# Seven of the 38 weight tiles of an attention step written by GpSimd instead of VectorE

## The diff under test

GpSimd gets a block of its own in this stage and writes the last 7 (`BY_POOL`) of the 38 weight matrices, all of the destination side, with the same `tensor_scalar`; VectorE writes 16 instead of 23. GpSimd waits for the weights of the step and for the sums of the step before, as VectorE does. TensorE waits for GpSimd's counter in those 7 tiles, VectorE waits for it before it overwrites the places of the destination side, and TensorE's piece ahead of the second group of look-ups (`MIDDLE_TILES`) has 12 tiles instead of 14.

```diff
-        BY_DVE = 2 * CAP - BY_ACT
+        BY_POOL = CAP * 2 // 5
+        BY_DVE = 2 * CAP - BY_ACT - BY_POOL
         EARLY = min(6, BY_ACT - 1)
-        MIDDLE_TILES = min(14, BY_DVE - 1)
+        MIDDLE_TILES = min(12, BY_DVE - 1)
...
                     eng.wait_ge(by_dve, BY_DVE * (a.j + 5 - len(place[n])))
+                    if n == DST:
+                        eng.wait_ge(by_pool, BY_POOL * (a.j + 1))
...
-                    for t in range(BY_ACT, 2 * CAP):
+                    for t in range(BY_ACT, BY_ACT + BY_DVE):
...
+        @block.gpsimd
+        def _(eng):
+            with eng.If(by_window(eng)):
+                eng.sem_inc(by_pool, 2 * BY_POOL)
+
+                def weigh(a):
+                    eng.wait_ge(weighed, a.j + 1)
+                    eng.wait_ge(multiplied, 4 + a.j)
+                    eng.sem_inc(begun_p, 1)
+                    for t in range(BY_ACT + BY_DVE, 2 * CAP):
+                        eng.tensor_scalar(weights[:, t, :], rowb[:, :], place[DST][a.ring(2)][:, t - CAP:t - CAP + 1],
+                                          weight[a.ring(2)][:, t:t + 1], ALU.is_equal, ALU.mult).then_inc(by_pool, 1)
+                cycles(eng, 0, W, weigh)
...
                         if t < BY_ACT:
                             eng.wait_ge(by_act, BY_ACT * (a.j + 3) + t + 1)
+                        elif t < BY_ACT + BY_DVE:
+                            eng.wait_ge(by_dve, BY_DVE * (a.j + 4) + t - BY_ACT + 1)
                         else:
-                            eng.wait_ge(by_dve, BY_DVE * (a.j + 4) + t - BY_ACT + 1)
+                            eng.wait_ge(by_pool, BY_POOL * (a.j + 1) + t - BY_ACT - BY_DVE + 1 + BY_POOL)
```

More of the change, by code:

```diff
@@ L1601, in windows_phase @@
             sem("wi_weighed"), sem("wi_begun"))
+        by_pool, begun_p = sem("wi_by_pool"), sem("wi_begun_p")
         by_act, by_dve, used_act, multiplied, copied = (
@@ L1784, in _ @@
                 body(At(W, W, 0), now=False, one=False, two=False)
+            with eng.Else():
+                eng.drain()
+        @block.gpsimd
[10 more added lines that the diff above has]
+                cycles(eng, 0, W, weigh)
             with eng.Else():
```

## The computation

```python
seg = jnp.concatenate([edge_list[:, 0], edge_list[:, 1]])
s_node = node_emb @ w_n
s_edge = edge_emb @ w_e
raw = s_node[seg] + jnp.concatenate([s_edge, s_edge]) + b
score = jax.nn.leaky_relu(raw, negative_slope=0.2)
m = jax.ops.segment_max(score, seg, num_segments=n_nodes)
ex = jnp.exp(score - m[seg])
denom = jax.ops.segment_sum(ex, seg, num_segments=n_nodes)
att = ex / denom_safe[seg]
ee2 = jnp.concatenate([edge_emb, edge_emb], axis=0)
agg = jax.ops.segment_sum(att[:, None] * ee2, seg, num_segments=n_nodes)
```

## Where the time went without the edit

| what | value |
|---|---|
| time, median of 3 runs | 4276.49 us (4275.16 to 4277.57) |
| time of the profiled execution | 4269.24 us |
| span of the profiled execution | 4267.4 us |
| PE (TensorE matmul) busy, whole span | 3508.5 us (82%) |
| DVE (VectorE) busy, whole span | 2467.4 us (58%) |
| ACT (ScalarE) busy, whole span | 1156.4 us (27%) |
| POOL (GpSimd) busy, whole span | 1174.4 us (28%) |
| stretch 3560 to 3760 us: DVE, PE, ACT, POOL busy | 190.59, 154.33, 115.70, 0.00 us |

### Profiler output for the unedited kernel

How to read it: one execution, slowest core, us unless ns; L and a number is a source line. 1 busy time by engine, 2 the same in 40 slices (tenths; PEclk the granted TensorE clock), 3 DMA queues, 4 the chain that set the end, 5 groups by cost and what they waited for, 6 DMA issues and landing times. The chain is left out here.

```text
span 4267.4 us, 89111 instructions
## 1 busy us (share of the span) xinstructions
PE 3508.5 (82%) x32107; PEld 3178.1 (74%) x32107; DVE 2467.4 (58%) x5307; ACT 1156.4 (27%) x3255; POOL 1174.4 (28%) x940
## 2 busy tenths in 40 slices
PE   3199988969999999999999993499991577777782
PEld 2188877858888888888888883488881577777772
DVE  8588867994444334433343340123226899999997
ACT  7388870000000000000000000000000565656651
POOL 0300000006666666666676661001200000000000
PEclk9999999989999999999999997799995788989886
DMA  3056565447878877877788873244431665656651
GB/s 103 8 240 252 246 270 202 150 123 237 264 236 255 258 235 243 256 234 251 241 269 254 255 254 101 74 151 149 151 127 32 237 233 213 226 214 225 240 216 37
DMA packets 233763, 849.35 MB, mean 199 GB/s; under 512 B 81855, under 2 KB 104435, under 8 KB 208440
## 3 DMA queue, kind: packets, MB, share of 16 engines
q1 hardware_dynamic: 156228, 727.97, 49.4%
q0 software_dynamic: 69984, 58.40, 5.1%
q10 hardware_dynamic: 7307, 59.78, 4.6%
HBM read 609.63 MB, written 236.42 MB: 198 GB/s over the span
## 5 line engine op out<-in xcount | busy, mean ns | idle before, releaser
L1092 PE MATMUL z_ps<-v_pieces,space 128*128 128x256 f16 x21609 | 2380.4, 274 | 206.2 <-issue 126.1
L1092 PEld LDWEIGHTS z_ps<-v_pieces,space 128*128 128x128 fp8e4 x21609 | 2123.0, 98 | 463.7 <-issue 209.8
L1008 POOL DMA_INDIRECT edge_list_src<-stage,place x850 | 1077.1, 1267 | 854.1 <-issue 818.4
L1136 DVE SCALAR_TENSOR_TENSOR v_z<-z_ps,k_keep,z_part 128x128 f32 (+1 forms) x441 | 154.4, 350 | 1321.5 <-ACT z_part L1113 1316.7
L1113 ACT ACTIVATE z_part<-z_ps,k_keep 128x128 f32<-128x128 f32 x441 | 158.2, 367 | 2434.6 <-PE z_ps L1092 1810.8
L732 ACT ACTIVATE a_matrix<-a_ps 128x784 fp8e4<-128x784 f32 x392 | 322.5, 824 | 66.5 <-PE a_ps L692 40.4
L703 PE MATMUL a_psz<-v_pieces,a_matrix 128*128 128x256 f16 x2401 | 324.1, 272 | 9.1 <-issue 7.5
L1867 PE MATMUL w_ps_sum<-w_rows_d,w_weights 128*128 128x129 f32 x1862 | 291.9, 325 | 0.0
L1867 PE MATMUL w_ps_sum<-w_rows_s,w_weights 128*128 128x129 f32 x1862 | 273.1, 304 | 22.1 <-ACT w_weights L1806 21.7
L1798 ACT ACTIVATE w_scores<-w_hot,w_lifted 128x128 f32<-128x128 bf16 x931 | 277.6, 393 | 16.3 <-DVE w_highest L1703 9.7
L1867 PEld LDWEIGHTS w_ps_sum<-w_rows_d,w_weights 128*128 128x128 f32 x1862 | 278.8, 238 | 0.0
(11 more groups left out here) (291 smaller groups left out, 2208.7 us busy)
## 6 DMA issues: line engine op xcount, KB each, us to landing
space<-adjacency SPq DMA_DIRECT2D x441, 784.0 KB, 9.7
edge_list_src<-zeros SPq DMA_DIRECT2D x49, 1263.5 KB, 6.0
w_rows_s<-edge_list_src SPq DMA_DIRECT2D x49, 1263.5 KB, 7.2
w_rows_d<-edge_list_dst SPq DMA_DIRECT2D x49, 1263.5 KB, 9.4
edge_list_dst<-stage ACTq DMA_DIRECT2D x36, 1163.8 KB
stage<-in_edge_attr_dram SPq DMA_DIRECT2D x36, 1120.0 KB
adjacency<-a_matrix SPq DMA_DIRECT2D x49, 784.0 KB
w_turned_s<-places_src SPq DMA_DIRECT2D x49, 640.0 KB, 5.2
```

Source lines behind the costliest of these rows:

```text
L1008: eng.indirect_dma_start(k["list"][1], bass.IndirectOffsetOnAxis(ap=place[b][:, e:e + 1], axis=0), stage[b][:, e, :], None).then_inc(scatt ...
L1092: m = eng.matmul(out, matrix[b][:, w, :], pieces[par][:, w, :], start=w == 0, stop=w == W - 1)
```

## Timing with the edit

Change in run time: -1.7%.

The kernel after the change takes 4202.51 us (median of 4 runs, 4198.71 to 4205.35) against 4275.82 us before (median of 4 runs, one more than in the table above): 73.3 us less, a ratio of 0.9828 with a 95% interval of 0.9811 to 0.9845. The profiled execution has a span of 4196.9 us.

A forecast was written before the change was run, and what follows sets the result against it. VectorE was taken to bound the attention steps. 1.83 us saved less 0.4 us disturbance gives 1.4 us in each of about 48 steps, 67 us, so 4209 us, between 4184 and 4256.

The forecast's parts named there:

- The time on the path: Attention steps: seven weight tiles off VectorE at 0.261 us each save 1.83 us a step, all on the path.
- The room of TensorE: Ahead of the second look-ups TensorE's 2.23 us wait shrinks; its piece behind them grows 9 to 11 tiles, about 0.8 us.
- GpSimd in time: In each attention step GpSimd's seven tiles, 2 to 5 us, end before the next second look-ups some 11 us later.
- The price of working side by side: VectorE and GpSimd getting in each other's way around the maximum's end, comparison and table chain: 0.4 us a step allowed.
- A slower kernel: A GpSimd tile costs 2 us or more, or holds VectorE up throughout: about 4390 us; chance of slower 0.13.

## Review

### Why the prediction was right, and where its sizes and one reason were off

**The main cause.** Seven weight tiles went off VectorE, which set the pace of the attention steps: it was busy for 190.59 of 200 us, and its waits for other engines and for loads in the stage came to 16.2 of 840 us. With those tiles left zero and written by nobody, the rest of the change in place, the kernel took 4189.38 us, 87.2 us less than before. With GpSimd writing them it took 4202.51 us, 73.3 us less. The difference, 13.1 us, is the price of GpSimd working beside VectorE, good to a few us by the spread of the runs, and about the same price, 12.8 us (8 to 18), came out when GpSimd's seven tiles were added to the kernel before, in a buffer that nobody reads.

**The time on the path: right.** The prediction took 0.261 us a tile from the spacing of VectorE's tiles (4.96 us for 19) and not the 0.346 us that a single record lasts, since records overlap; seven gave 1.83 us a step and 88 us in all. Measured: 87.2 us without disturbance, and in the timeline 4.96 us for 19 tiles became 3.16 us for 12.

**The room of TensorE: right, for a wrong reason.** It was said that TensorE's wait ahead of the second look-ups would shrink and its longer piece behind them fit. The waits of the whole stage went from 102.4 us in 46 steps to 35.2 us in 38, 2.23 to 0.93 us each. The reason given, two tiles fewer ahead of the look-ups, works the other way: TensorE then comes to the look-ups earlier and waits longer. With 14 tiles put back ahead of them the waits fell further, to 17.9 us in 39 steps, and the kernel took 4199.76 us, the same within the interval. What shortened the wait is VectorE, which reaches the comparison `w_turned_d` that the look-ups wait for 1.8 us earlier in each step; the move of the two tiles brought nothing that could be measured.

**GpSimd in time: right, on a wrong size.** A tile was estimated at 0.3 to 0.7 us from an add and an iota of GpSimd. Undisturbed it takes 0.79 us, in the mean of all tiles 0.86 us, and in the steps shown seven take 5.9 to 6.0 us, not 2 to 5. They were in time all the same. The wait that would end the room is not TensorE's, as the prediction had it, but VectorE's, ahead of overwriting the places that the tiles read. In one step the tiles ran from 3697.75 to 3703.75 us and VectorE's row that overwrites the places began at 3710.02 us, 6.3 us later. With GpSimd begun 7.30 us behind the start of the maximum in place of 1.02 to 2.20 us, the tiles took 7.66 us in the step looked at and VectorE waited 0.70 us for them; over the stage it waited 40.3 us for GpSimd, and the kernel took 4242.35 us. The room is real, but a start 5 to 6 us later uses it up.

**The price of working side by side: right in kind, too large.** 0.4 us a step was allowed, with no row to rest on. Measured it is 13.1 us in 48 steps, 0.27 us a step, and not evenly: 4.7 us are a single wait for GpSimd's first tiles, which the prediction had not thought of, and the other 8 us come to 0.17 us a step. Half of that is one row, VectorE's comparison behind the maximum, 0.961 us in the median with GpSimd and 0.877 us without. The rest lies mostly in the rows right behind it: from 3600 to 4040 us the copy in the short chain took 0.20 us in the mean with GpSimd and 0.16 without, a subtraction there 0.208 and 0.159, and the four source tiles 0.365 and 0.343 each. This term is most of the 6.5 us between the 4209 us forecast and the 4202.51 us measured. That the guess came so near was luck.

**A slower kernel: did not come.** The prediction's condition for it was that a GpSimd tile costs 2 us or more, or holds VectorE up for its whole length. GpSimd's tiles do run beside VectorE's maximum with no price that shows: the maximum has a median of 4.329 us before and after. Where the two engines do get in each other's way, in the comparison behind the maximum (`w_turned_s`), it is in the step shown mostly GpSimd that waits:

```profile
3715.80 2.06 POOL L1802 TENSOR_SCALAR w_weights<-w_row,w_place_d,w_weight 128x128 f32<-128x128 bf16 x2
3717.04 1.58 POOL L1802 TENSOR_SCALAR w_weights<-w_row,w_place_d,w_weight 128x128 f32<-128x128 bf16 x2
```

In this timeline of the kernel after the change, in a narrow window, the tile that began at 3715.80 us was followed by the next at 3717.04 us, 1.24 us later where 0.78 us is usual. The comparison that VectorE began at 3715.95 us took 0.96 us in place of 0.88. So the meeting cost GpSimd 0.46 us and VectorE 0.08 us.

The Trainium skill, SBUF — State Buffer, section "Who interferes with whom", says that a `tensor_scalar` of VectorE in a two-port mode and a GpSimd instruction compete for one pair of ports, that the one that issues first holds it for its whole length, and that a `tensor_reduce` never competes on trn2. By the maximum's 4.329 us in both traces, the last agrees. That the comparison is in such a mode is not shown here. If it is, GpSimd did not hold the pair for as long as its record lasts: its tile began 0.15 us ahead of the comparison and lasts 0.79 us undisturbed, so by these rows the comparison would have been held for about 0.64 us (3715.80 plus 0.79, less 3715.95) and not for 0.08. In no step after the change was the comparison longer than 1.083 us, 0.21 us above its 0.877 us without GpSimd. Whether a tile holds the pair for only a part of its record was not tried. With GpSimd begun later in the step, a comparison and a one-hot of VectorE began 0.08 and 0.15 us ahead of a tile; they kept their 0.87 and 1.49 us, and the tiles took 1.46 and 2.00 us, so there the one that began first was not held.

### What to carry to other kernels

When one engine sets the pace, moving part of its small instructions to an engine that is idle in that stage is worth their spacing times their number, even where the new engine takes three times as long for each (0.79 against 0.261 us here). Here the result was wanted late enough, and most of the work lay beside an instruction that was not slowed by it; the same seven tiles begun 5 to 6 us later in each step cost 40 us of the 73. Look for every buffer that the moved work reads: the first one to stall may be the old engine, waiting to overwrite it, and not the engine that uses the result. And to put less work ahead of a wait makes the wait longer: TensorE waited 35.2 us in all with 12 tiles ahead of its look-ups, and 17.9 us with 14.

### What the runs showed of the hardware beyond that

- GpSimd's `tensor_scalar` on 128x128 takes 0.79 us undisturbed, though its iota on the same shape takes 0.232 us and its add 12.29 us for 6272 elements, which would be 0.25 us for 128 of them.
- GpSimd's first such instruction in the stage began only at 3350.43 us, and VectorE waited 4.68 us for it and the six behind it; in all kernels in which it wrote tiles that wait was there (4.7 us, or 6.0 us with GpSimd begun later in the step), and without its tiles it was gone. The weights that it needs were ready at 3339.31 us. The trace has two records of a change of GpSimd's configuration ahead of it, at 3339.6 and 3339.7 us, 10.8 us before; in the other kernels this gap was 7.0 to 12.1 us. The Trainium skill, GPSIMD Engine Reference, section "2.1 Instruction dispatch", tells of a load of code of about 6 us at the first call of a freshly loaded routine. Whether that is what filled these 10.8 us was not tried.
- Beside each other both engines' weight tiles get a little slower: with GpSimd begun later in the step, so that its tiles ran beside VectorE's, VectorE's 12 took 3.47 in place of 3.16 us, and GpSimd's followed each other every 0.83 us in place of 0.78.
